# A graph layer's edge stage: one gather in 48 becomes 128 single-row transfers from register addresses, issued by SyncE

## The diff under test

In each of the 32 full turns, GpSimd issues three gathers instead of four for slot 5 (the tile with n % 12 = 5). The rows of k = 3 of that tile come by 128 transfers of 512 bytes each from SyncE. SyncE loads the 128 node numbers of the turn into `row_idx` on one partition ahead of the turn, reads four at a time into registers, and issues for each a transfer from that row of `p_table` to its partition of `g_buf`; 32 of them follow each of the four loads of `edge_attr` in a turn. Before a turn's first load SyncE also waits for TensorE to be past slot 5 of the turn before and for the node numbers. TensorE waits for slot 5's three gathers and for four further semaphores, one for each 32 rows.

```diff
+        def by_rows(n):
+            return n % U == ROW_SLOT and n < TURNS * U          # U = 12, ROW_SLOT = 5, ROW_K = 3
...
+            row_src = src[0:FULL * GE].rearrange("(g p k) -> g k p", p=P, k=K)
+            def load_row_indices(it):
+                sp.dma_start(row_idx[:, :], row_src[ds(count(it, ROW_SLOT), 1), ROW_K, :], allow_slow_non_contiguous=True).then_inc(row_idx_in, 16)
+
+            def fetch_rows(it, c):
+                part = P // CU
+                for p in range(c * part, (c + 1) * part, 4):
+                    _, nodes = nc.values_load_multi_w_load_instructions(
+                        row_idx[0:1, p:p + 4], engines=(mybir.EngineType.SP,), min_val=0, max_val=N - 1,
+                        skip_runtime_bounds_check_because="node numbers are below N")
+                    for i, node in enumerate(nodes):
+                        sp.dma_start(g_buf[p + i:p + i + 1, ROW_SLOT, ROW_K * C:(ROW_K + 1) * C],
+                                     p_dram[ds(node, 1), :]).then_inc(rows_in[c], 16)
...
             def turn_b(it, groups, base_step=False):
                 for c in range(groups // H):
+                    if groups == U and c == 0:
+                        wait(sp, z_ready, count(it - 1, ROW_SLOT + 1))
+                        sp.wait_ge(row_idx_in, 16 * (it + 1))
                     load_edges(it, c)
+                    if groups == U:
+                        fetch_rows(it, c)
+                        if c == CU - 1:
+                            load_row_indices(it + 1)
...
+            load_row_indices(0)
             turn_b(0, U, base_step=True)
...
             def gather(n, rows):
-                for k in range(K):
+                for k in range(ROW_K if by_rows(n) else K):
...
-                pe.wait_ge(g_in[s], 16 * K * (it + 1))
+                if s == ROW_SLOT and not (isinstance(it, int) and it == TURNS):
+                    pe.wait_ge(g_in[s], 16 * ROW_K * (it + 1))
+                    for landed in rows_in:
+                        pe.wait_ge(landed, 16 * (P // CU) * (it + 1))
+                elif s == ROW_SLOT:
+                    pe.wait_ge(g_in[s], 16 * (ROW_K * it + K))
+                else:
+                    pe.wait_ge(g_in[s], 16 * K * (it + 1))
```

More of the change, by code:

```diff
@@ L40 @@
 WIN = 48
+ROW_SLOT = 5
+ROW_K = K - 1
 HALF = 64
@@ L138, in gnn_kernel @@
         flag = sb("flag", [1, 1], I32)
+        row_idx = sb("row_idx", [1, P], I32)
         IB = BLK * GE
@@ L225, in gnn_kernel @@
         g_in = [sem(f"g_in{s}") for s in range(U)]
+        row_idx_in = sem("row_idx_in")
+        rows_in = [sem(f"rows_in{c}") for c in range(CU)]
         e_turned = sem("e_turned")
```

## The program it belongs to

```python
h   = relu(layernorm(x))                        # 6250 nodes x 128
e   = concat([h[src], edge_attr], axis=1)       # 200000 edges x 256
e   = elu(batchnorm(e @ w1.T + b1))
s   = segment_sum(e, dst)                       # dst is sorted
agg = s / max(count(dst), 1)
out = x + elu(batchnorm(concat([x, agg], axis=1) @ w2.T + b2))
```

## Baseline

| | before |
|---|---|
| median of 3 runs | 2539.06 us (2538.05 to 2539.79) |
| the profiled execution | 2544.75 us, its span 2542.9 us |
| mean granted TensorE clock | 0.843 |
| PE busy | 1814.2 us (71%), 12227 instructions |
| POOL busy | 1757.0 us (69%), 1819 instructions |
| DVE busy | 933.1 us (37%) |
| ACT busy | 760.3 us (30%) |
| chain that ended last | POOL 60%, issue 20%, PE 17%, DMA 2% |
| of it by line | gathers (L506) 58% |
| DMA | 424.93 MB in 163488 packets |

### Profiler output for the unedited kernel

One profiled execution on the slowest core, in us unless ns is written; L12 is line 12 of the kernel. 1 busy time (PEld: TensorE's weight loads), 2 busy tenths in 40 slices (PEclk: granted clock), 3 DMA queues, 4 the chain that ended last, 5 costly groups with the idle time before them and its releaser, 6 DMA issues.

```text
span 2542.9 us, 42654 instructions
## 1 busy us (share of the span) xinstructions
PE 1814.2 (71%) x12227; PEld 1339.6 (53%) x12227; DVE 933.1 (37%) x2158; ACT 760.3 (30%) x1282; POOL 1757.0 (69%) x1819
## 2 busy tenths in 40 slices
PE   5666666666666676667666666766666699999996
PEld 4444444444444454445444444444444478888883
DVE  5422222222222222222222222222222478888886
ACT  5222222222222222222222222222222255555554
POOL 4777777777777777777777777777777645555542
PEclk8787878888888878887888878787888799999997
DMA  5544444454444445444544444444545477777751
GB/s 161 157 162 159 156 153 163 151 164 152 159 156 158 156 151 164 151 163 152 161 154 161 155 153 162 153 162 151 164 152 163 141 245 234 238 242 233 241 181 51
DMA packets 163488, 424.93 MB, mean 167 GB/s; under 512 B 33512, under 2 KB 53502, under 8 KB 163451
## 3 DMA queue, kind: packets, MB, share of 16 engines
q1 hardware_dynamic: 112972, 321.73, 35.5%
q0 software_dynamic: 50048, 102.50, 16.2%
q10 hardware_dynamic: 432, 0.33, 0.1%
HBM read 315.57 MB, written 108.86 MB: 167 GB/s over the span
## 4 chain that ended last, share of the span: by engine, by line
POOL 60%; issue 20%; PE 17%; DMA 2%; DVE 1%; SPq 1%; ACT 1%; POOLq 0%; DVEq 0%; ACTq 0%
POOL edge_buf L506 58%; PE ps L687 7%; PE ps L698 7%; PE ps L708 2%; POOL edge_buf L538 1%; DMA p_table<-edge_buf 1%; PE ps L762 1%; PE ps L763 0%; DMA edge_buf<-p_table,src_idx 0%; DMA edge_buf<-z_edges 0%; DVE edge_buf L924 0%; PE ps L648 0%; ACT edge_buf L898 0%; SPq L339 0%; SPq L348 0%
## 5 line engine op out<-in xcount | busy, mean ns | idle before, releaser
L506 POOL DMA_INDIRECT edge_buf<-p_table,src_idx x1564 | 1484.6, 949 | 492.1 <-issue 475.3
L648 PEld LDWEIGHTS ps<-ident,edge_buf 128*128 128x128 f32 x3128 | 497.2, 237 | 994.5 <-DMA edge_buf<-p_table,src_idx 956.5
L648 PE MATMUL ps<-ident,edge_buf 128*128 128x128 f32 x3128 | 555.2, 333 | 639.2 <-DMA edge_buf<-p_table,src_idx 638.9
L980 DVE BATCH_NORM_STATS2 stats<-edge_buf 128x512 f32 (+1 forms) x384 | 266.5, 694 | 1392.7 <-ACT edge_buf L829 1391.3
L829 ACT ACTIVATE edge_buf<-ps 128x512 f32<-128x512 f32 x391 | 233.4, 597 | 1484.3 <-PE ps L648 1480.0
L645 PE MATMUL ps<-edge_buf,wT 128*128 128x512 f32 (+1 forms) x782 | 547.0, 788 | 0.0
L538 POOL TENSOR_SCALAR edge_buf<-edge_buf,bn_k 128x1024 f32<-128x1024 f32 x196 | 234.5, 1197 | 218.1 <-PE ps L687 200.3
L636 PE MATMUL ps<-ident,edge_buf 128*128 128x128 f32 x1564 | 298.9, 326 | 0.6 <-DVE flag L964 0.6
L850 ACT ACTIVATE edge_buf<-ps,minus_one 128x1024 f32<-128x1024 f32 x196 | 218.1, 1113 | 202.3 <-PE ps L687 202.3
L1055 DVE SCALAR_TENSOR_TENSOR edge_buf<-edge_buf,ps 128x1024 f32<-128x1024 f32 x196 | 237.5, 1212 | 24.3 <-ACT edge_buf L850 15.7
L821 ACT ACTIVATE edge_buf<-ps 128x512 f32<-128x512 f32 x391 | 232.0, 594 | 28.3 <-PE ps L636 22.1
(11 more groups left out here) (93 smaller groups left out, 570.6 us busy)
## 6 DMA issues: line engine op xcount, KB each, us to landing
edge_buf<-in_edge_attr SPq DMA_DIRECT2D x130, 768.0 KB
z_edges<-edge_buf SPq DMA_DIRECT2D x130, 768.0 KB, 3.6
edge_buf<-z_edges SPq DMA_DIRECT2D x130, 768.0 KB, 4.2
edge_buf<-p_table,src_idx POOLq DMA_INDIRECT x1564, 2.6
p_table<-edge_buf SPq DMA_DIRECT2D x7, 448.0 KB, 3.0
agg<-inverse_counts SPq DMA_DIRECT2D x31, 101.0 KB, 5.1
out<-edge_buf SPq DMA_DIRECT2D x12, 256.0 KB, 2.3
x_sb<-in_x SPq DMA_DIRECT2D x1, 896.0 KB, 8.7
```

Of the source, the lines that this page charges most:

```text
L506: pool.indirect_dma_start(out=g_buf[0:rows, n % U, k * C:(k + 1) * C], out_offset=None, in_=p_dram[:, :], in_offset=bass.IndirectOffsetOnA ...
L648: last = pe.matmul(bank[:, k * rows:(k + 1) * rows], g_buf[0:rows, s, k * C:(k + 1) * C], ident[0:rows, 0:rows], start=False, stop=(k == K ...
L980: dve.bn_stats(own, z_buf[:, s % EB, 0:K * rows]).then_inc(z_counted, 1)
```

## Expected

SyncE was to bound the edge stage: rows 58, large issues 4 and idle 9 us make a 71 us turn against GpSimd's 60, about 330 us more over 31 turns. Forecast 2870 us, range 2540 to 3250.

## Measured

New time over old: 1.3928, so slower.

| | before | after |
|---|---|---|
| median | 2539.11 us (2538.05 to 2539.79, 4 runs) | 3536.03 us (3535.75 to 3538.04, 4 runs) |
| ratio, 95% interval | | 1.3928 (1.3904 to 1.3953) |
| span of the profiled execution | 2542.9 us | 3535.2 us |
| one turn of 12 tiles in the edge stage | 60.0 us (48 x 1.25) | 91.2 us (1521.40 to 1612.63) |
| mean granted TensorE clock | 0.843 | 0.716 |

31.2 us more in a turn, over 32 turns, are 998 us: the whole difference of 997 us lies in the edge stage.

A forecast was written before the change was run, and what follows sets the result against it.

The forecast's parts named there:

- what is given back: GpSimd in the edge stage: 32 gathers of 1.25 us fewer save 40 us; alone that would give about 2499 us.
- what takes over: Edge stage: SyncE's turn of 71 us replaces GpSimd's of about 60, adding about 330 us over 31 turns.
- the price of a row: SyncE's one-partition transfers: between 0.28 and about 0.5 us a row, taken as 0.45, 58 us a turn; break-even near 0.37.
- the idle stretch: SyncE between turns: about 9 us without issue, a 2.6 us landing and two to three TensorE tiles, 2-3 us each.

## Looking back

### Why the prediction was right in direction and too low in size

**Cause of the outcome.** The kernel took 3536 us instead of 2539 because SyncE's program, register loads, address arithmetic, issues and two pauses in sequence, became longer than GpSimd's turn: 91.2 us against 60.0. With the rows' addresses fixed, the same 128 transfers and the same waits for them took 2500.4 us; with the register-addressed rows sent to a tile that nobody reads, and no wait for them on TensorE, the kernel still took 3442.9 us. So the transfers did not do it, and TensorE's wait for them accounts for at most 93 of the 997 us; the rest is SyncE's time to issue them.

**Right: what is given back.** The prediction had 32 gathers of 1.25 us, 40 us, come through if rows were cheap enough, near 2500 us with rows at or under 0.35 us. At 0.30 us a row, with fixed addresses, it was 2500.4 us.

**Right: what takes over.** It had SyncE's turn (rows, large issues, and a stretch between two turns in which it issues nothing) replace GpSimd's turn. The chain that ended last went from GpSimd 60% to SyncE's queue 57%.

**The step that failed: the price of a row.** It took 0.45 us, from 0.28 us between fixed transfers and a guess within a bound of about 0.5 that was read off a gap between two large transfers, with the register loads as a share without a number. A row took 0.57 us between two register loads, and with the first load of each burst of 32 rows and occasional stalls about 0.59: four bursts of 18 to 19.3 us are about 76 us a turn against the 58 predicted. That term alone is some 18 of the 20 us by which the turn was too short (71 against 91.2), and over 32 turns most of the 666 us between the 2870 us predicted and the 3536 measured. The biggest piece above the 0.30 us of a row with a fixed address is the register load: 0.56 us for four numbers, 0.15 us a row with its gap. It needed no guess, since SyncE's one load of the flag in the kernel before had taken 480 ns. The DMA: Bandwidth & Descriptors page of the Trainium skill (section Latency and other measured facts) has a floor of about 600 ns for such a load, which the compiler amortizes by unrolling four times; the trace comes near it and lies below, with a median of 557 ns for four numbers and 480 for one. The other piece is address arithmetic, about 0.09 us a row. With most of both removed by reusing four numbers for 32 rows, the issue of a burst's rows fell from about 17.8 to 10.9 us and the kernel to 2614 us; no run removed the one without the other.

**Half right: the idle stretch.** The prediction had 9 us a turn, from landing and two to three tiles on TensorE before the next load may start. That wait was there, and shorter: TensorE had turned the tiles for the next load 6.8 us after the issue of the last row ended (1509.95 to 1516.74 us). But 11.5 us passed until that load, and what ended last was something that the prediction did not have: two pauses of SyncE, 4.5 us after its jump back to the start of its loop and 1.9 us three instructions later. The short one is not a wait for the next turn's node numbers, which had landed 2.1 us after their issue, 7 us before it began; when their load was split and moved a burst earlier, the pause was gone and the kernel took 3507 us, but the pause was also gone in the run with one register load for each 32 rows, where their load stood as before. Both pauses go with instruction packets: the instruction queue moved 214 packets after the change, 27 before and 29 with fixed addresses, whose loop is shorter; two of the packets came in the long pause and one in the short one, and the two runs without the short pause moved 184 and 182. So fetches of instructions are the likeliest reading of both, though no run changed the fetch alone. The Runtime: NRT & Kernel Launch page of the Trainium skill (section Instruction fetch mechanics) says that a taken branch to a target outside the fetched window stalls until it is fetched; the trace agrees with that as far as the packets and their times go.

**Side effects that cost little of their own.** TensorE waited 1001 us for single rows and GpSimd 1029 us for TensorE, and the mean granted clock fell from 0.843 to 0.716. The two waits follow from SyncE's turn: when TensorE no longer waited for rows, only 3 us a turn came back. What the lower clock costs, no run isolates; the work of TensorE is 15% of the chain that ended last.

### What to carry to other kernels

Before work goes to an engine that looks idle, add up its new instruction stream, not only the transfers: for each item the issue, the address arithmetic, and the share of the register load, from rows of that same engine, even if there is only one. An idle queue with a budget of 47 gathers, 58.75 us, took 128 fixed transfers at 0.30 us for nothing and was overrun by the same transfers at 0.59 us: 39 us gained in the one case and 997 us lost in the other. Also leave room for what the engine does between the items: here the large issues and the stretch between two turns took over 15 of the 91.2 us. Also ask what stands in line behind the new work on that engine: here the loads and stores of the main stream did.

### What the runs showed of the hardware

- A register load of four numbers on SyncE took 488 to 1304 ns, 557 in the median. The first one of a burst, right behind the issue of a 768 KB load, took 1.16 to 1.24 us in three of four bursts of the turn looked at and 0.50 us in the one that began it; why is open.
- Reusing four register values for 32 rows removed address arithmetic too (512 computations instead of 4096). The kernel took 2614 us with that, 391 less than expected from the missing register loads alone; at 0.09 us each the computations are some 320 of it, and the missing short pause (31 x 1.9 us) about 60 more.
- In the changed kernel a load of 128 scattered 4-byte numbers landed 2.1 us after its issue began, and a row of 512 bytes 1.25 us after.
- A jump back over the long loop was followed by about 4.4 us without an instruction on SyncE in each turn looked at (4.53, 4.31, 4.33, 4.45 us), and three instructions later by a second pause (1.91, 2.05, 1.98, 2.09 us). The second one is absent with one register load for each 32 rows and with the node numbers loaded a burst earlier, where the instruction queue moved some 30 packets fewer.
